# Softmax attention: value matmuls between the second and third score of the next key tile, context copied in the first key tile and turned in the second

### What does this kernel compute?

```python
q = (x @ Wq + bq).reshape(B, S, N_HEADS, D_K).transpose(0, 2, 1, 3)   # k, v alike
scores = jnp.einsum('bhqd,bhkd->bhqk', q, k) * scale
attn = jax.nn.softmax(scores, axis=-1)
context = jnp.einsum('bhqk,bhkd->bhqd', attn, v)
```

### What does the change do?

The value matmuls of a key tile stood at the end of the next tile, behind its fourth score and the max matmuls. Now they stand in the next tile between its second and third score. The copy of the finished context stood in the second key tile of the next unit, behind the second score; now it follows the last value matmuls, in the first key tile. The turn stood at the end of the third key tile and now stands at the end of the second. No step is added or taken away.

```diff
                             for j in range(HG):
 
                                 yield "score", s, kt, j
-                                if kt == 1 and j == 1 and (s or not first):
-                                    yield "context", s - 1, 0, 0
                                 if not (last and ahead >= UNITS):
                                     yield "max", ahead, tile + j // 2, 1 - j % 2
+                                if j == 1 and kt:
+                                    yield "values", s, kt - 1, 0
+                                elif j == 1 and (s or not first):
+                                    yield "values", s - 1, KT - 1, 0
+                                    yield "context", s - 1, 0, 0
                                 if kt == KT // 2 and j == 1 and not (last and s == UNITS - 1):
                                     yield "shift", s + 1, 0, 0
-                            if kt:
-                                yield "values", s, kt - 1, 0
-                            elif s or not first:
-                                yield "values", s - 1, KT - 1, 0
-                            if kt == 2 and (s or not first):
+                            if kt == 1 and (s or not first):
                                 yield "turn", s - 1, 0, 0
                             if kt == 5 and not (last and s == UNITS - 1):
                                 yield "rows", s + 1, 0, 0
```

### What does the profiler show before the change?

One profiled execution on the slowest core, in us unless ns is written; L12 is line 12 of the kernel. 1 busy time (PEld: TensorE's weight loads), 2 busy tenths in 40 slices (PEclk: granted clock), 3 DMA queues, 4 the chain that ended last, 5 costly groups with the idle time before them and its releaser, 6 DMA issues. The chain is left out here.

```text
span 732.5 us, 12489 instructions
## 1 busy us (share of the span) xinstructions
PE 551.7 (75%) x3857; PEld 290.2 (40%) x3858; DVE 463.6 (63%) x851; ACT 416.7 (57%) x764; POOL 119.6 (16%) x174
## 2 busy tenths in 40 slices
PE   4997029994535699999999999999998746049991
PEld 3876029993310122222222222222222136049991
DVE  3465203434859799999989999989993057114443
ACT  1122405551430388888888888888888845216550
POOL 2000472332010000000000000000005011623332
PEclk9999559997675599999999999999999985569996
DMA  7970011112156000101000010101000000111114
GB/s 179 200 248 1 29 40 40 47 48 79 34 177 209 13 4 10 34 12 34 13 30 15 4 33 11 33 11 30 4 2 2 0 2 0 40 37 44 47 43 130
DMA packets 40264, 36.06 MB, mean 49 GB/s; under 512 B 4224, under 2 KB 35392, under 8 KB 40224
## 3 DMA queue, kind: packets, MB, share of 16 engines
q1 hardware_dynamic: 37728, 30.42, 15.3%
q0 software_dynamic: 2496, 5.13, 2.1%
HBM read 19.84 MB, written 15.51 MB: 48 GB/s over the span
## 5 line engine op out<-in xcount | busy, mean ns | idle before, releaser
L1212 DVE TENSOR_REDUCE halves<-psum 128x2 f32<-128x1024 f32 x256 | 301.0, 1218 | 29.3 <-PE psum L1281 26.1
L1243 ACT ACTIVATE probs<-psum 128x512 f32<-128x512 f32 x512 | 265.6, 600 | 61.1 <-PE psum L1268 61.0
L1281 PE MATMUL psum<-kst,qst 48*128 48x512 bf16 x512 | 166.4, 410 | 23.3 <-DVE halves L1212 11.3
L1268 PE MATMUL psum<-qst,kst 51*128 51x512 bf16 x512 | 156.1, 387 | 18.1 <-ACT probs L1243 13.3
L1311 PE MATMUL psum<-probs,vst 128*32 128x512 f32 x1024 | 137.2, 608 | 9.9 <-ACT ctxT L1253 9.8
L1268 PEld LDWEIGHTS psum<-qst,kst 51*128 51x128 bf16 x512 | 39.6, 94 | 160.6 <-ACT probs L1243 127.4
L739 PE MATMUL psum<-f_xT,f_w_now 128*128 128x128 f32 x736 | 93.9, 283 | 1.7 <-DVE f_xT L660 0.9
L739 PEld LDWEIGHTS psum<-f_xT,f_w_now 128*128 128x128 f32 x736 | 89.4, 199 | 3.1 <-DVE f_xT L642 1.6
L700 ACT ACTIVATE f_up<-psum 128x512 f32<-128x512 f32 x46 | 27.5, 597 | 86.4 <-PE psum L739 86.4
L1281 PEld LDWEIGHTS psum<-kst,qst 48*128 48x128 bf16 x512 | 36.9, 94 | 68.2 <-DVE halves L1212 48.6
L642 DVE COPY f_xT<-psum 128x128 f32<-128x128 f32 x44 | 12.8, 291 | 76.8 <-PE psum L727 76.8
(11 more groups left out here) (180 smaller groups left out, 479.2 us busy)
## 6 DMA issues: line engine op xcount, KB each, us to landing
w_sb<-L_ffn_w SPq DMA_DIRECT2D x1, 4096.0 KB, 28.3
qst<-q_parts SPq DMA_DIRECT2D x64, 48.0 KB
kst<-k_parts SPq DMA_DIRECT2D x32, 96.0 KB
slots<-empty SPq DMA_DIRECT2D x2, 1483.5 KB, 17.6
f_xin<-slots SPq DMA_DIRECT2D x46, 64.5 KB, 1.8
work<-ys SPq DMA_DIRECT2D x8, 256.0 KB, 3.7
q_parts<-parts SPq DMA_DIRECT2D x4, 384.0 KB, 3.1
k_parts<-parts SPq DMA_DIRECT2D x4, 384.0 KB, 3.3
```

The source lines that it names most:

```text
L1212: dve.tensor_reduce(halves[:, s % 2, half, qt, 2 * pair:2 * pair + 2], bank, AX_X, ALU.max, negate=True).then_inc(dve_drained, 1)
L1243: act.activation(probs[:, a % 4, j, :], bank, ACT.Exp, scale=SCALE).then_inc(act_drained, 1)
L1268: pe.matmul(bank, kst[at:at + ROWS, b, j // 2, a * P:(a + 1) * P], qst[at:at + ROWS, s, j // 2, :], start=True, stop=True).then_inc(act_fi ...
L1281: last = pe.matmul(bank[:, j, :], qst[at:at + PROWS, s, pair, qt * P:(qt + 1) * P], kst[at:at + PROWS, b, pair, half * 512:(half + 1) * 51 ...
```

### How long did it take before?

| | before |
|---|---|
| median of 3 runs | 735.19 us (734.9 to 737.09) |
| profiled execution | 734.33 us, span 732.5 us |
| PE busy over the span | 551.7 us (75%) |
| DVE busy | 463.6 us (63%) |
| ACT busy | 416.7 us (57%) |
| POOL busy | 119.6 us (16%) |

### What was predicted before the run?

The prediction took a closed ring between TensorE and ScalarE to bound the plain key tile, with VectorE nearly as tight. It summed 735.2 + 22 - 7 = 750 us, range 740 to 759.

### What happened to the run time?

New time over old: 1.0178, so slower.

The changed kernel took 749.48 us (median of 4 runs, 748.77 to 752.49) against 736.14 us for the kernel before in the same comparison: a ratio of 1.0178, 95% interval 1.0141 to 1.0215. It is slower by about 13 us: the interval lies wholly above 1, and it leaves open whether the loss is more than 2%.

A forecast was written before the change was run, and what follows sets the result against it.

The forecast's parts named there:

- Ring: Chain in 128 key tiles: value matmuls, third score, two exponentials, signal; 2.47 us becomes 2.64, +0.17 per tile, +22 us.
- Turn: Turn of the finished context, in the attention units: said to cost about the same as before, nothing added.
- Copy of the context: Context copy falls into ScalarE's idle stretch, value matmuls stop waiting behind it: 16 x 0.45 = 7 us back.
- 728 us: Strongest opposite case: VectorE's 2.35 us paces plain tiles, which stay at 2.47 us; context gain remains; faster given 0.12.
- Shift rows: Shift rows in the attention units: said to cost about the same as before, nothing added.
- The sum: Whole kernel: 735.2 us plus 22 for the longer key tiles minus 7 for the context copy gives 750 us.

### Why was the prediction right, and where its terms were off?

**The main cause of the slowdown is that the value matmuls now wait for the last exponential of their own key tile.** Taking away that wait, with the value matmuls at their new place but on a key tile whose exponentials were done long before (and copy and turn one key tile later with them), brought the kernel from 749.48 to 735.81 us and most plain tiles from 2.56 back to 2.39 us.

Before, one chain lay between two sets of value matmuls: value matmuls, first score, its exponential, fourth score (which needs that bank). In the first and last of the four groups of heads this is 0.99 + 0.42 + 0.60 + 0.05 + 0.33 = 2.39 us, the measured tile; in the two middle groups, which run as a loop, the tile took 2.47 us. Now the chain is value matmuls, third score, two exponentials one after the other: 1.00 + 0.42 + 1.09 + 0.05 = 2.56 us, the measured tile in all groups. One more exponential adds 0.49 us, and the step by way of the fourth score, 0.33, falls away. With half of VectorE's maxima left out the tile stayed at 2.56 us, which rules out VectorE as its pace.

The forecast was 22 us lost by a longer ring (a closed chain that repeats) in each of 128 key tiles, and 7 us won back by the copy of the context. Against the measured tiles its terms stand like this.

**Ring: right in kind, too large.** The prediction said that 2.47 us becomes 2.64, +0.17 us over 128 tiles, +22 us. The plain tile went from 2.44 to 2.56 us on average, +0.12; over 128 tiles that would be 15 us. The error was taking 0.51 us from score to exponential out of one tile and putting it into the new sum. That figure holds in the two middle groups of the kernel before (tile 2.47 us); in its other groups, and in every plain tile of the changed kernel, it is 0.42. So the new tile was put 0.08 us too high, and the old one is 0.08 us shorter in half of the units. In the first and last group the forecast of +0.17 us was met (2.39 to 2.56), in the middle ones it was +0.09. The terms that the prediction listed for the old tile add up to 2.43 us and not 2.47; the 0.04 us that are missing are the signal from the exponential to the fourth score, which it counted in the new sum only.

**Turn: "about the same as before" was wrong.** Over the lengthening that it gave to every tile, the prediction put the turn (the transposing of a finished context) at no further cost. The tile with it went from 2.99 to 3.50 us, 0.51 us a unit and nearly as much as the five plain tiles together (0.58); in the prediction's terms that is 0.39 us more than the plain tile's lengthening, or 6 us over 16 units. Behind the fourth score the turn takes one of the two places through which tiles go to VectorE, in the middle of TensorE's stretch, and both it and the next max must wait for reductions. Timeline of the changed kernel:

```profile
408.11 0.42 PEld L1298 LDWEIGHTS psum<-tab,ctxT 128*128 128x128 f32 x4 [0.42 <-DVE halves L1211]
...
408.25 1.23 DVE L1211 TENSOR_REDUCE halves<-psum 128x2 f32<-128x1024 f32 x1 [0.41 <-PE psum L1280]
...
409.53 0.09 PEld L1280 LDWEIGHTS psum<-kst,qst 48*128 48x128 bf16 x1 [0.74 <-DVE halves L1211]
...
410.07 1.07 PE L1310 MATMUL psum<-probs,vst 128*32 128x512 f32 x8
```

The max matmul at 409.53 starts right after the reduction of 408.25 to 409.48 has freed its bank, and the value matmuls stand behind it in TensorE's order. With the turn moved right behind the value matmuls of the same key tile, the tile fell to 3.15 us and the kernel to 745.32 us. With half of VectorE's maxima left out it fell to 2.96 us with the turn at the same place as in the changed kernel; the 0.40 us that stay above a plain tile are less than the turn's own 0.59 us on TensorE (408.11 to the next score at 408.70). With the wait for the exponential taken away it stayed at 3.49 us, so this loss is not the longer ring's.

**Copy of the context: as said.** The prediction gave 0.45 us a unit, 7 us, on top of the ring. In the kernel before, the tile with the copy lasted 3.14 us, 0.70 above a plain tile; in the changed kernel 2.78, 0.22 above a plain tile: 0.48 us a unit. With copy and turn moved but the value matmuls left at the end of the tile it is 2.59 us, and the whole kernel takes 727.44 us (ratio to before 0.9914, 0.9881 to 0.9947). The prediction had named 728 us as the time if only this gain were left.

**Shift rows**, also put at "the same" apart from the ring, went from 2.74 to 2.88 us, +0.14, about what every tile was given. But this tile stayed at 2.88 us with the wait for the exponential taken away, so the ring is not why; no run tested what is.

**The sum** of +22 - 7 came within a microsecond of the measured 749.48 us partly by luck: the ring was put about 7 us too high, and the turn, which was given nothing of its own, cost 6 us. What the forecast had right is the sign, the kind of chain and the offset between the two parts of the change: measured apart, the place of the value matmuls costs 22 us and the copy with the turn gives 9 back. But the 22 us are not the ring in 128 tiles, as forecast: 13.7 us of them went with the wait, and the other 8.4 us, mostly the turn, belong to the place.

The busy shares would not have told this. The Trainium skill, in "Perfetto Trace Analysis", section "Identifying the Most-Contended Engine", says to find the bottleneck engine by occupancy and to optimize it first; for TensorE it says to go by the share of the peak arithmetic and of the weight loads instead of matmul busy time. Here the kernel with copy and turn alone moved (727 us) and the changed kernel (749 us) run the same instructions; they keep PE busy for 553.2 and 553.0 us, its weight loads for 289.3 and 287.2 and VectorE for 463.9 and 466.8. The busy times are nearly the same, and the difference lies in the chain between the engines. The Trainium skill's section "Optimization Strategy" in "Perfetto Trace Analysis", which sends one to the gaps on an engine and to the semaphore behind each, fits: the gap of 0.39 us ahead of the value matmuls' load, and ScalarE's exponentials as its releaser, name the cause.

### What carries over to other kernels?

Where several engines walk one list of steps through small rings of buffers, write down, before moving a step, the closed chain from that step to its next occurrence, with every wait that holds it up. A consumer that is moved ahead can make the chain longer by the producer's operations that it then has to wait for (here one exponential), and pays for it in each round. If a consumer has to stand earlier, letting it lag one round further, where the buffers allow it, takes the wait away (here 749.48 to 735.81 us); leaving it where it was took 727.44 us. Take the durations of such a chain from several places (inside and outside a loop), and check a moved rare step, such as a transpose, against the ring whose slot it takes.

### What did the runs show that was not expected?

In the kernel before, plain tiles last 2.39 us in the first and last group of heads and 2.47 us in the two middle groups, which run as a loop; the 0.08 us lie between the first score behind the value matmuls and its exponential (0.42 against 0.51 us). In the changed kernel, and with the value matmuls one key tile later, that distance is 0.42 us in the loop too. In the kernel before this exponential is the first of its key tile, which waits for two semaphores, in the loop against values from registers; in the other two it is the third, with one wait. That fits, but no run changed that wait alone, so it is not shown.
